# Where additions, low rows and weight pieces stand among the groups of a routed-expert layer

### What does this kernel compute?

```python
# x: 2 x 2048 x 256, float32; e = 1e-5 in both norms
agent = q @ w_conv1                                  # q, k, v from x @ w_qkv.T
agent_attn = softmax(einsum('bn,bnc->bc', agent * scale, k))
agent_v = softmax(einsum('bc,bnc->bn', agent_attn, v))
att = softmax(agent[:, :, None])[...] * einsum('bn,bnc->bc', agent_v, v)[:, None, :]
x = layernorm(x + att)
scores = softmax(x @ gate_w.T)                       # 8 experts, the best 2 per token
z = sum over the 2 experts of weight * gated_mlp(x, W1[e], W2[e])      # hidden 192
z = z + gated_mlp(x, Ws1, Ws2)                       # shared expert, hidden 384
out = layernorm(x + z)
```

### What was edited?

Three changes of order. In group 0 the low rows of group 1 are made before the additions, and all four additions stand together. In groups 2 to 5 three additions stand before the third block's low part and one after the routed input is added; they were two and two, with the second two before it. GpSimd starts a weight piece of groups 1 to 4 only when VectorE has refined the root of group q+2.

```diff
                 if q == 0:
                     rough_rstd(2)
                 elif q < 5:
+                    pool.wait_ge(s_rs, 2 * (q + 2) + 2)
                     low(5 + q)
...
                 if g == 0:
                     hidden_lo(0, 2)
+                    rows_lo(1)
                     token_shift(1)
-                    layer_norm(after, range(0, 2))
+                    layer_norm(after, range(G))
                 if g > 1 and after < NG:
-                    layer_norm(after, range(2, G))
+                    layer_norm(after, range(2, G - 1))
                 if g:
                     hidden_lo(g, 2)
-                rows_lo(g + 1)
-                if g == 0:
-                    layer_norm(after, range(2, G))
+                if g:
+                    rows_lo(g + 1)
                 for u in range(2):
                     add_routed_input(g, u)
+                if g > 1 and after < NG:
+                    layer_norm(after, range(G - 1, G))
```

### What did one profiled run look like?

One profiled execution on the slowest core, in us unless ns is written; L12 is line 12 of the kernel. 1 busy time (PEld: TensorE's weight loads), 2 busy tenths in 40 slices (PEclk: granted clock), 3 DMA queues, 4 the chain that ended last, 5 costly groups with the idle time before them and its releaser, 6 DMA issues.

```text
span 340.4 us, 7797 instructions
## 1 busy us (share of the span) xinstructions
PE 312.0 (92%) x2190; PEld 278.0 (82%) x2190; DVE 269.6 (79%) x1101; ACT 191.0 (56%) x424; POOL 204.8 (60%) x241
## 2 busy tenths in 40 slices
PE   2879899999999989999999999999999999988980
PEld 1455788779798879888898999999999999988770
DVE  1886779765889898885799977777789889789786
ACT  1054686547474554545454666555556588668573
POOL 4049650746668767685667444457576866766670
PEclk9979999799999999999999999999999999999995
DMA  6978420211292111153257544448998988975963
GB/s 211 392 249 276 127 65 0 97 35 64 69 247 70 64 64 66 65 168 124 97 186 235 156 137 133 129 132 180 250 205 205 247 194 193 231 225 154 347 208 123
DMA packets 31383, 54.63 MB, mean 160 GB/s; under 512 B 4880, under 2 KB 22544, under 8 KB 31344
## 3 DMA queue, kind: packets, MB, share of 16 engines
q1 hardware_dynamic: 23136, 29.82, 29.5%
q0 software_dynamic: 8208, 24.32, 25.4%
HBM read 29.73 MB, written 24.40 MB: 159 GB/s over the span
## 4 chain that ended last, share of the span: by engine, by line
PE 55%; DVE 20%; DMA 8%; POOL 6%; issue 5%; ACT 5%; SPq 1%; DVEq 0%; ACTq 0%; POOLq 0%
PE bank L1121 17%; PE bank L1152 9%; PE bank L1004 8%; POOL rows_in L590 4%; PE bank L1085 4%; PE bank L1028 4%; PE bank L988 3%; PE bank L877 3%; DMA x<-rows_out 2%; DVE xs L1249 2%; DMA xs<-rows_out 2%; DVE htlo L1458 2%; PE bank L1132 2%; DMA xs<-x 2%; DVE mix L1452 2%
## 5 line engine op out<-in xcount | busy, mean ns | idle before, releaser
L648 POOL DMA_INDIRECT rows_out<-stage,place x71 | 69.7, 982 | 53.3 <-ACT stage L823 37.7
L590 POOL DMA_INDIRECT rows_in<-x,slot x64 | 64.6, 1010 | 46.0 <-DVE slot L1364 29.5
L1121 PE MATMUL bank<-w1hi,bx 128*128 x284 | 64.3, 348 | 1.6 <-DVE bx L1473 1.2
L1121 PEld LDWEIGHTS bank<-w1hi,bx 128*128 128x128 f32 x284 | 48.4, 188 | 2.9 <-issue 2.7
L805 ACT ACTIVATE stage<-bank 128x384 f32<-128x384 f32 (+1 forms) x36 | 17.5, 487 | 40.0 <-PE bank L1121 39.9
L823 ACT ACTIVATE stage<-bank,weight 128x256 f32<-128x256 f32 x71 | 30.1, 470 | 14.9 <-PE bank L1152 14.7
L1121 PE MATMUL bank<-w1lo,bx 128*128 x142 | 36.3, 337 | 0.0
L1473 DVE TENSOR_TENSOR bx<-bank,bx 128x512 fp32r<-128x512 f32 (+1 forms) x36 | 24.5, 684 | 11.4 <-ACT bx L747 10.9
L1004 PE MATMUL bank<-xthi,ws1hi 128*128 128x512 f32 x96 | 32.0, 416 | 0.0
L1028 PE MATMUL bank<-ws2hi,hthi 128*128 128x256 f32 x96 | 28.5, 297 | 3.3 <-DVE htlo L1458 1.9
L1004 PE MATMUL bank<-xtlo,ws1hi 128*128 128x512 f32 x96 | 30.5, 399 | 0.0
(11 more groups left out here) (251 smaller groups left out, 870.8 us busy)
## 6 DMA issues: line engine op xcount, KB each, us to landing
stage<-rows_in SPq DMA_DIRECT2D x71, 133.0 KB
xs<-rows_out POOLq DMA_DIRECT2D x12, 512.0 KB, 7.2
xs<-x SPq DMA_DIRECT2D x8, 512.0 KB, 8.4
out<-xs SPq DMA_DIRECT2D x7, 512.0 KB, 4.4
stage<-w_t SPq DMA_DIRECT2D x8, 384.0 KB, 3.8
rows_in<-clear SPq DMA_DIRECT2D x16, 133.0 KB
rows_out<-stage,place POOLq DMA_INDIRECT x71, 3.9
stage<-w_t SPq DMA_DIRECT2D x2, 512.0 KB, 4.2
```

Source lines behind the costliest of these rows:

```text
L590: pool.indirect_dma_start(rows_in[0:E * CAP, :], bass.IndirectOffsetOnAxis(slot[:, q * G + t, k:k + 1], 0), x2[q % 2][:, t, :], None).then ...
L648: pool.indirect_dma_start(rows_out[:, :], bass.IndirectOffsetOnAxis(place[:, 2 * j + b:2 * j + b + 1], 0), by[j % 4][:, b * C:(b + 1) * C] ...
L1121: mm = pe.matmul(bank_h[j % 2][:, b, 0:F], bx[j % 2][:, (2 * b + k) * P:(2 * b + k + 1) * P], w[:, bass.ds(e, 1), k, :], start=(a == 0), s ...
```

### How fast was the old version?

| | |
|---|---|
| median of 3 runs | 341.94 us (340.53 to 342.99) |
| the profiled execution | 342.24 us, span 340.4 us |
| TensorE busy | 312.0 us, 92% |
| VectorE busy | 269.6 us, 79% |
| GpSimd busy | 204.8 us, 60% |
| ScalarE busy | 191.0 us, 56% |
| chain that ended last | PE 55%, DVE 20%, DMA 8%, POOL 6%, issue 5%, ACT 5% |

### Did it help?

The kernel now needs 3.2% more time.

The changed kernel took 353.84 us (median of 10 runs, 351.07 to 355.96), the one before 342.8 us beside it: a ratio of 1.032 (95% interval 1.028 to 1.036), 11 us slower. The profiled execution took 355.2 us, with a span of 353.3 us.

The account below looks back on a forecast made before the run. TensorE was taken as the bound in the groups, its waits there 3.7 us. Gains of 0.8 + 1.2 (clock, weighted) + 1.0 + 1.2 less 2.2 us give 2.0 us, hence 339.9 us, range 336.9 to 342.4.

Parts of the forecast that it names:

- late root among the scatters: Groups 3 and 5: GpSimd's rough root, between scatters the next normalisation waits for, comes later; a loss of 0.6 us each.
- strongest other way: All four groups: the delayed rough root holds back the scatters while the clock dips as before; about 343.5 us.
- The bound: In the groups TensorE works nearly without a break, waiting 3.7 us; more gain than that only from its clock.
- The early low rows: Group 1: low rows come 1.2 us earlier, closing TensorE's 0.8 us wait; the clock then probably stays up.
- keep the clock up: Stretch after group 1's first wait: 4.5 us at 0.62 becomes 2.8 us; up to 1.7 us, weighted 1.2.
- lose 1 us in group 1: Group 1: VectorE waits for the scatters and the root anyway, so part of the early gain is lost, 1 us.
- The held weight pieces: Groups 2 and 4: VectorE regains about 2 us, TensorE's product waits are 1.4 us; 1.0 us in the sum.
- One addition fewer ahead of the third block: Four TensorE waits ahead of the third block shrink by some 0.4 us each; 1.2 us in the sum.

### Why was the prediction wrong?

The forecast was 339.9 us, 2 us faster, with a range up to 342.4 us and a chance of 0.06 for slower by over 1%. The kernel took 353.84 us, 11 us slower.

**The main cause.** The change puts the fourth addition of a group behind the routed input. ScalarE starts a group's squares only when all four additions are done, GpSimd makes the rough root from the squares, and that root stands between the fourth and the fifth scatter; the next normalisation waits for the eighth scatter to land, TensorE's transposes wait for the normalisation, and the routed input and the addition come after them. This closes a loop, and its turn grew from 16.5 to 18.7 us, four times. The kernel before with only its additions parted took 353.56 us, and the changed kernel with the additions put back took 340.59 us.

**The step that failed.** The prediction named the late root among the scatters, and gave it "0.6 us each on groups 3 and 5". The term was mis-sized: it measured 2.2 us a turn in four turns, 8.9 us. Two things made the size wrong.
- The prediction speaks of the fourth addition and its own square alone, and shows no working for the 0.6 us. The trace before already had the row that says otherwise: the mean ahead of the squares is one instruction over four tiles (128x4), so three more squares of 0.49 us went behind the addition. With ScalarE taking the first three squares without waiting for the fourth addition, the changed kernel took 345.15 us and a turn 17.1 us.
- It was charged to two groups, not to four. But in the kernel before the way round over normalisation, squares, root and scatters took nearly as long as TensorE's work. The normalisation of groups 4, 6 and 7 was let go by the landing of the scatters, and their rows were ready only 0.2 to 0.3 us before TensorE took them (those of groups 3 and 5 0.7 and 1.3 us before). The squares of group 3 were done 0.3 us before the fourth scatter ended. A path with so little slack lengthens the turn by nearly all that is put on it, and every later turn starts from there: in each of groups 2 to 5 the squares began 2.7 us later behind the high rows than before, and a turn took 2.2 us more. The prediction had a late root in all four groups as its strongest other way, and put it at about 343.5 us, 1.6 us above the kernel before.

**What the scatters have to do with it.** With GpSimd's rough root moved behind all eight scatters of a group, and the additions still parted, the changed kernel took 341.71 us, level with before. The root itself came hardly earlier (121.26 against 121.43 us in group 3); the wait ahead of it no longer held four scatters. The Trainium skill, "PSUM — Partial Sum Buffer", section "Engine vs sequencer instructions", says that GpSimd's queue is strictly first in, first out. The trace agrees: the fifth scatter stood behind a 4.44 us wait that it did not need.

**The bound.** That TensorE bounds the groups and that its waits there come to 3.7 us was right as read, and it caps a gain. It says nothing of a loss: TensorE's waits do not show how near the second path is.

**The early low rows** of group 1 were to close a 0.8 us wait, keep the clock up (together 2.0 us) and lose 1 us in group 1. The wait went, and the stretch after it ran at a granted clock of 1.00, the 2.4 GHz level, where it had 0.62 as a mean. But all of it was given back: with this part alone in the kernel before, it took 343.65 us, a ratio of 1.001 (0.997 to 1.005). VectorE waited 3.55 us for the root behind GpSimd's scatters. The prediction had expected a loss in group 1, and put it too small.

**The held weight pieces** (GpSimd starts a piece only when VectorE has refined the root) were to give 1.0 us and to move the pieces onto other VectorE work. With this hold alone in the kernel before, it took 341.27 us, a ratio of 0.996 (0.992 to 1.000): about 1.4 us. A root step fell from 0.66 to 0.16 us, the ten steps of groups 2 and 4 from 6.1 to 1.6 us together (the forecast had about 2 us given back there), and an addition of group 3 took 2.07 us in place of about 0.5. The Trainium skill, "SBUF — State Buffer", section "Who interferes with whom", says that a VectorE instruction with two inputs in SBUF contends with a GpSimd instruction that reads SBUF, and that the one that comes second is blocked for the whole of the other. For the root steps the trace agrees: one took 0.66 us beside subtractions of 0.71 us each (2.84 us for four). The addition lost 1.6 us, more than two such subtractions, so a wait for one of them does not account for it; no run took that apart.

**One addition fewer ahead of the third block** was to take 1.2 us from TensorE's waits for that block's low part. It took next to nothing: in groups 2 to 5 these waits came to 1.2 us before and 1.1 us after. VectorE was hardly late there. Before, it began the low part 0.06 us after ScalarE had the high part, in each of the four groups (in group 3 at 112.86 us, the high part being ready at 112.80); in the changed kernel it stands 0.3 us first and begins 0.03 to 0.04 us after it (115.47 and 115.44 us). TensorE's wait is set by ScalarE's high part, not by the addition ahead of it.

**What is left open.** The two profiled spans differ by 12.9 us. The four turns hold 8.9 us, and the offset of the last group's first scatter between the two profiles is 9.6 us (181.20 against 171.63). From there to the end the changed kernel's profile is 3.3 us longer again (172.1 against 168.8 us), as is that of the kernel before with only the additions parted (172.2). Both show a stretch of 10 us at a granted clock of 0.83, from 310 to 320 us, and a wait for the transposed rows of 2.1 and 1.9 us where the kernel before had 1.2. The kernel before with only the early low rows, where no addition of groups 2 to 5 moved, has a like stretch (0.86 from 300 to 310 us), a like wait of 1.9 us and 170.3 us from that scatter to the end, so the parted additions are not the only thing that brings it. No run took this apart.

### What carries over to other kernels?

Before work is moved "off" the bound engine's path, follow the thing moved through every engine that waits for it, and read from the width of the first consumer's instruction how much of its work waits along. Where a pipelined loop hands rows over several engines and back, compare the length of the whole way round with the bound engine's own work in a turn: if they are nearly equal, a microsecond added costs nearly a microsecond in every turn. On a queue that also issues transfers, put an instruction that may have to wait for another engine behind the transfers, not among them. Here this gave nothing over the kernel before, where the root had no wait; it took away the cost of a late one.

### What did the runs show that was not expected?

One of GpSimd's scatters took 2.01 us in all five kernels in which the four additions of group 0 stand together, and 0.97 us in the three in which two and two stand around the low rows. The additions read two tensors in SBUF and ran from 61.1 to 62.7 us in the changed kernel, the scatter from 61.63 us. That they hold it up was not tried by itself; it moved the rough root by about 1 us.

The granted clock followed the same change: 0.62 after a wait of 0.8 us and a run of small gate matmuls, 1.00 after the same matmuls with no wait ahead, in the kernel with the early low rows alone and in the changed one. Twelve matmuls of the first block took 4.5 us in the stretch at 0.62 and 2.9 us at 1.00; with the early low rows alone nothing of that reached the kernel's time.
